# Attention 1: the diagonal mask moves from a TensorE matmul into VectorE's row-maximum pass

### What does this kernel compute?

```python
# 32 heads of 64, 8 key/value heads, S = 1024
q = rope(x @ Wq.T + bq); k = rope(x @ Wk.T + bk); v = x @ Wv.T + bv
scores = einsum('bkgsd,bktd->bkgst', q, k) * 64 ** -0.5 * key_weights
scores = where(causal, scores, -inf)
o = einsum('bkgst,bktd->bkgsd', softmax(scores), v)
s = o @ Wo.T + bo
```

### What was edited?

The mask matmul behind each diagonal piece goes, so every piece of the maxima is one matmul. A mask of 512 columns (384 of zero, then the 128 of the diagonal block) is loaded once. On VectorE the reduction of a diagonal piece becomes one pass that adds the last w columns of this mask to the bank, negates, writes the result back to the bank and takes the minimum into the column that held the negated maximum before. An empty instruction stands ahead of that pass. The four pieces of a head without a diagonal keep the old reduction.

```diff
@@ tables
+FAR = -1e30
+        MASKW = sb("MASKW", [P, 512], BF16)
+                        load(sp, MASKW[:].bitcast(U16), din["mask1w"])
+    out["mask1w"] = np.concatenate([np.zeros((P, 512 - P), np.uint16), out["mask1"]], 1)
@@ maxima (TensorE)
                     bank = PS[:, B_M + c % 2, 0:w]
-                    ins = nc.tensor.matmul(bank, QH[:, hh, t * P:(t + 1) * P],
-                                           KHL[:, p, first:first + w], start=True, stop=not last)
-                    if last:
-                        ins = nc.tensor.matmul(bank[:, w - P:w], IDB[:], MASK1[:], start=False, stop=True)
-                    ins.then_inc(m_scored, 1)
+                    nc.tensor.matmul(bank, QH[:, hh, t * P:(t + 1) * P],
+                                     KHL[:, p, first:first + w], start=True, stop=True).then_inc(m_scored, 1)
@@ reduce_maxima (VectorE)
                     dst = MN[:, s, t:t + 1] if t < NT or not last else MN2[:, s, t - NT:t - NT + 1]
-                    v.tensor_reduce(dst, PS[:, B_M + c % 2, 0:w], AX, ALU.max, negate=True).then_inc(m_reduced, 1)
+                    bank = PS[:, B_M + c % 2, 0:w]
+                    if last:
+                        dve.nop(nofuse=True)
+                        v.tensor_tensor_reduce(out=bank, in0=bank, in1=MASKW[:, 512 - w:512], scale=-1.0,
+                                               scalar=-FAR, op0=ALU.add, op1=ALU.min,
+                                               accum_out=dst).then_inc(m_reduced, 1)
+                    else:
+                        v.tensor_reduce(dst, bank, AX, ALU.max, negate=True).then_inc(m_reduced, 1)
```

More of the change, by code:

```diff
@@ L1872, in layouts @@
     r, k = np.arange(P)[:, None], np.arange(P)[None, :]
-    far = np.float32(-1e30)
+    far = np.float32(FAR)
     mask0 = np.zeros((P, T, WIDTH0), np.float32)
```

### Where does the old version spend its time?

The page is one execution under the profiler, slowest core; times in us unless marked ns, Lnnn a source line. Parts: engine busy times, 40 slices in busy tenths (PEclk is TensorE's granted clock), DMA queues, the critical chain, the costliest instruction groups (busy, mean ns, idle before and its releaser), DMA issues.

```text
span 1509.7 us, 25726 instructions
## 1 busy us (share of the span) xinstructions
PE 1390.3 (92%) x7427; PEld 1065.3 (71%) x7427; DVE 988.0 (65%) x2225; ACT 660.3 (44%) x1776; POOL 464.5 (31%) x1097
## 2 busy tenths in 40 slices
PE   4789999699999999998998999999999999999999
PEld 4578888588888888887875656565555565656578
DVE  5535555588888888887356576767576767676511
ACT  2223332355555555555003454554545454545520
POOL 2231311354445544553111222222232323231130
PEclk7889999899999999999998999999999999999999
DMA  5624340110010000100100001010101010101000
GB/s 183 151 77 136 89 115 0 32 32 17 16 31 16 17 30 16 31 0 1 44 4 16 1 15 59 15 32 16 31 15 30 8 38 8 37 8 43 23 22 21
DMA packets 48612, 55.69 MB, mean 37 GB/s; under 512 B 17704, under 2 KB 43264, under 8 KB 48544
## 3 DMA queue, kind: packets, MB, share of 16 engines
q1 hardware_dynamic: 48544, 54.91, 13.1%
HBM read 53.32 MB, written 1.31 MB: 36 GB/s over the span
## 4 chain that ended last, share of the span: by engine, by line
PE 43%; DVE 6%; issue 2%; ACT 1%; POOL 0%; DVEq 0%; ACTq 0%; POOLq 0%
PE PS L1227 14%; PE PS L1240 6%; PE PS L1191 4%; PE PS L1189 4%; PE PS L1205 4%; PE PS L1270 4%; PE PS L1420 4%; PE PS L1263 2%; DVE MN L1443 2%; PE PS L1208 1%; DVE KHL L1475 1%; DVE BIG L1489 1%; PE PS L1321 1%; DVE RAW L1455 1%; DVE BIG L1500 1%
## 5 line engine op out<-in xcount | busy, mean ns | idle before, releaser
L1443 DVE TENSOR_REDUCE MN<-PS 128x1 f32<-128x512 f32 (+3 forms) x384 | 209.4, 553 | 138.6 <-PE PS L1208 92.5
L1661 ACT ACTIVATE PT<-PS 128x512 f32<-128x512 f32 (+3 forms) x384 | 185.6, 490 | 256.7 <-PE PS L1191 253.5
L1227 PE MATMUL PS<-PT,V 128*65 128x512 f32 (+3 forms) x768 | 290.3, 487 | 4.9 <-ACT ROWS L1671 2.9
L1189 PE MATMUL PS<-QH,KHL 128*128 128x512 f32 (+3 forms) x384 | 202.8, 528 | 0.0
L1792 POOL TENSOR_SCALAR_AFFINE_SELECT PT<-PT 128x128 f32<-128x128 f32 x256 | 87.0, 347 | 356.6 <-ACT PT L1661 356.1
L1227 PEld LDWEIGHTS PS<-PT,V 128*65 128x65 f32 x768 | 95.0, 139 | 81.1 <-issue 52.5
L901 ACT ACTIVATE PB<-PS,MX 128x256 f32<-128x256 f32 x128 | 60.9, 476 | 183.3 <-DVE MX L824 183.3
L1205 PE MATMUL PS<-KHL,QH 128*128 128x512 f32 (+3 forms) x384 | 136.2, 356 | 4.9 <-DVE MN L1443 4.7
L1191 PE MATMUL PS<-QL,KH 65*128 65x512 f32 (+3 forms) x384 | 133.4, 348 | 0.0
L1780 POOL TENSOR_TENSOR TMP<-RAW,T 128x160 f32<-128x160 f32 x128 | 67.5, 550 | 162.9 <-DVE RAW L1455 97.9
L606 DVE TENSOR_TENSOR BIG<-BIG 128x512 f32<-128x512 f32 x48 | 39.2, 816 | 99.0 <-ACT BIG L575 90.0
(11 more groups left out here) (239 smaller groups left out, 3413.4 us busy)
## 6 DMA issues: line engine op xcount, KB each, us to landing
WR<-in_w SPq DMA_DIRECT2D x24, 384.0 KB, 3.4
ROWS<-reciprocals SPq DMA_DIRECT2D x32, 256.0 KB, 3.5
BIG<-routing_weights SPq DMA_DIRECT2D x16, 384.0 KB, 5.4
BR<-in_b SPq DMA_DIRECT2D x24, 192.0 KB, 3.5
BIG<-routing_weights SPq DMA_DIRECT2D x16, 256.0 KB, 5.0
BIG<-in_gate_t SPq DMA_DIRECT2D x8, 384.0 KB, 5.6
BIG<-in_up_t SPq DMA_DIRECT2D x8, 384.0 KB, 6.2
BIG<-in_down_t SPq DMA_DIRECT2D x8, 384.0 KB, 6.7
```

The costliest lines, as they stand in the source:

```text
L1189: nc.tensor.matmul(bank, KHL[:, p, j * P:(j + 1) * P], QH[:, hh, first:first + w], start=True, stop=False)
L1227: ins = nc.tensor.matmul(PS[0:HD1 + 1, B_O, first - half * 512:512], V1[:, p, j, :], PT[:, at:at + w], start=(j == 0), stop=end)
L1443: v.tensor_reduce(dst, PS[:, B_M + c % 2, 0:w], AX, ALU.max, negate=True).then_inc(m_reduced, 1)
L1661: nc.scalar.activation(PT[:, at:at + w], PS[:, B_ST + c % 3, 0:w], ACT.Exp).then_inc(expd, 1)
```

### What were the times without the change?

| | before |
|---|---|
| time, median of 3 runs | 1509.17 us (1509.05 to 1512.25) |
| the profiled execution | 1511.39 us, span 1509.7 us |
| granted TensorE clock, mean | 0.979 |
| TensorE (PE) busy | 1390.3 us (92%) |
| weight loads (PEld) busy | 1065.3 us (71%) |
| VectorE (DVE) busy | 988.0 us (65%) |
| ScalarE (ACT) busy | 660.3 us (44%) |
| GpSimd (POOL) busy | 464.5 us (31%) |
| steady part, 1000 to 1080 us: PE, DVE busy | 77.63 us, 55.38 us of 80 |

### What happened to the run time?

The kernel needs nearly the same time, 0.34% less.

The changed kernel takes 1506.39 us (median of 7 runs, 1504.77 to 1507.05) against 1511.81 us for the kernel before in the same comparison (1509.05 to 1513.21). The ratio is 0.9966 with a 95% interval of 0.9955 to 0.9976: 0.34% faster, some 5 us.

The account below looks back on a forecast made before the run. The prediction took TensorE, its instructions almost without a gap in attention 1, as the bound: 14 us gained less 6 us lost on the path gives 8 us less, 1501 us, with a range from 1489 to 1517 us.

Parts of the forecast that it names:

- 14 of 18 us gained: On TensorE in attention 1: 256 mask matmuls removed free 18 us at most; VectorE's pace in projection heads leaves 14 us.
- One mask is 0.07 us, not its record's 230 ns: On TensorE: a mask matmul holds the engine 0.07 us before the next start, as its 230 ns record overlaps its neighbours.
- The new pass costs 0.2 us of VectorE: On VectorE: empty instruction and running total add about 0.2 us a pass, 51 us over 256, mostly in idle time.
- 6 us lost on the path: VectorE's added work on the critical path: 3 us at projection heads' ends plus 3 us in the first two heads.
- The 3 us counted for the ends of eight heads with a projection: At each projection head's end two masked passes lie on the path: 8 x 2 x 0.2 = 3 us lost.
- The 3 us counted for the first two heads: In the first two heads the maxima run with no scores beside them: 16 x 0.2 = 3 us lost.
- The way to the other side: In projection heads, a pass 0.5 us longer would cost 32 us against 14 gained, ending at 1527; chance of slower 0.22.

### Why the prediction had the direction and missed the size

**Main cause.** The change made the kernel faster by 5 us, as removing 256 mask matmuls from the engine that bounds it should, but about half of the masks stood ahead of a wait for VectorE that took their saving back. With the masks removed and nothing added on VectorE the kernel took 0.9941 of the time before (0.9920 to 0.9962), 8.9 us less, where 256 x 0.07 us are 18. In a head without a projection (three of each four) the four masks of the last pieces gave 0.28 us, four times 0.07. The four of the first pieces (0 to 3) gave 0.10 without the new pass, and with it the stretch became 0.02 us longer. There TensorE waits, at the head's first value matmul, for VectorE to reduce piece 1 and to copy the last head's outputs out of the bank: in one such head it is 3.51 us from the first scores to that matmul before, 3.49 after. Only the masks of pieces 0 and 1 stand ahead of that reduction; those of pieces 2 and 3 filled the wait. In the changed kernel the matmul of piece 1 ends 0.13 to 0.15 us earlier in the head, but the pass behind it starts only 0.02 to 0.04 us earlier, since it begins 147 ns behind that matmul where the plain reduction began 38 ns behind. The value matmul then comes between 0.03 us earlier and 0.04 later.

**The step that failed: 14 of 18 us gained.** The forecast said that TensorE's instructions follow one another almost without a gap, and let only the heads with a projection lose part of the gain. The mechanism missed a wait in the other heads, and with it the term was mis-sized: 9 us, not 14. The busy share hid the wait: TensorE shows 77.63 of 80 us busy, since the record of the last mask matmul ahead of the first value matmul, 230 ns, covers most of the time to the next start. The starts tell it: that time was 0.25 us in the head shown, and 0.25 to 0.38 us as the median of each of the three heads without a projection in a group, not 0.07. With the change applied to the first four pieces alone, 28 heads (seven groups of four, by the medians of a trace) took 0.36 us less, and with it applied to the last four alone 5.55 us less, against 6.19 for the whole change. In the heads with a projection the forecast was right that VectorE takes a part: without the new pass their eight masks gave 0.20 us, not 0.56.

**One mask is 0.07 us, not its record's 230 ns: right.** In stretches in which nothing waits each removed mask moved the next piece by 0.07 to 0.08 us. The median from a mask matmul's start to the next start was 66 ns, with a record of 230 ns. The Trainium skill's page "TensorE: Matmul & The Clock Gate", section "Single matmul latency", has a formula for a single bf16 matmul at full clock, by which 128 columns take an estimated (398 + 128) / 2.4, about 219 ns, most of it not streaming but a constant share; the trace's record, whose end is modelled, is near it.

**The new pass costs 0.2 us of VectorE: wrong, and it mattered little.** It was 701 against 683 ns for 512 columns, and the accumulator's read went mostly under the next instruction: VectorE got 9.5 us busier, not 51. What the pass costs is its later start, 147 against 38 ns behind the matmul that it waits for; with the empty instruction ahead of the plain reduction it was 106. In two of the three heads without a projection the copy also starts 0.52 us behind the pass's start, where it was 0.45 or 0.46 behind the reduction's.

**6 us lost on the path: near in size by luck, and in other places.** The new pass with the masks kept cost 0.35% (0.17 to 0.53), 5.3 us; with the masks gone it cost 3.3 us over the 28 heads (9.50 less without it, 6.19 with it). The 3 us counted for the ends of eight heads with a projection are 0.10 us a head there, under 1 us in all (seven of the eight have masks; the first group's projection runs ahead of the maxima). The 3 us counted for the first two heads aren't seen: from their first maximum matmul to the first scores it is 25.0 us before (812.67 to 837.69) and 24.5 after (812.92 to 837.43), and between 24.2 and 25.5 in all eight traces, whichever reduction they have. Most of the loss lies in the first four pieces of the heads without a projection, 0.12 us each, which the forecast hadn't named: the same place where the gain was swallowed. So a gain put some 5 us too high and a loss put some 3 us too high cancel in part, and the forecast total is nearer than its terms.

**The way to the other side**, a time of 1527 us, asked for a pass 0.5 us longer than the reduction. It was 0.02 us longer.

What is settled and what not: that the change gives next to nothing in the first four pieces is shown by running the two halves apart, by the medians over the heads of one trace each. Their whole times don't show it: with the change in the first four pieces alone the kernel took 0.24% longer than before, with the change in the last four alone the same (1.0003, 0.9993 to 1.0012). The profiled executions lost 4.9 and 3.1 us more than the kernel before in the two heads behind the loop's jumps; what the other executions lost is open. Whole times also hold what isn't the change's: the first maximum matmul starts between 810.3 and 815.2 us in the eight traces, though up to it the kernels differ in the loading of one mask at most. That the copy alone is the gate fell: moved ahead of the reduction of piece 1 it gave 0.23 and 0.15 us against the changed kernel in two of the three heads of a group without a projection and took 0.25 in the third, since VectorE's queue holds both.

### What carries over to other kernels?

Before pricing an instruction taken off a busy engine, look at starts, not at the busy share: find where the distance from one start to the next is longer than undisturbed (here 0.25 us, not 0.07), for a wait for another engine can end there. What is saved between such a wait and the instruction that the other engine waited for only lengthens the wait, also where the saved instruction's own next start is close: in a head without a projection three of the four masks ahead of the first value matmul had 0.04 to 0.07 us to the next start, yet only the first two brought that matmul forward, by 0.13 us at most and with the plain reduction alone. When work moves to an engine with idle time, its price is not its duration but how much later it starts and releases on the few waits that end with it. Time experiments of half a per cent by the steady state in the trace as well as by the clock: a changed program can also change what its loop's jump costs.

### What did the runs show of the hardware that was not expected?

- A VectorE pass over PSUM with a second bf16 input, three operations, a write back to PSUM and a running minimum took at most 16 ns longer than the plain reduction: 299, 432, 550 and 701 ns for 128 to 512 columns, against 291, 423, 549 and 685 ns before.
- An empty instruction between the wait and the reduction delays the reduction's start: 106 ns behind the end of the awaited matmul's record instead of 37, with the same reduction behind it and the same matmul ahead of it.
- The jump back of the loop cost a head about 1.1 us in the kernel before and the changed one, 1.6 to 1.9 us in the one with the copy earlier, and 1.9 to 3.7 us in the two with the change in half of the pieces, which differ from them in a few instructions of the loop. In these two TensorE's idle time there is put down to nothing that the profile shows, up to 2.8 us at once, and behind three of their four jumps the clock was granted at 1.2 GHz (0.50). Why they stall longer wasn't tried.
